# Gated delta net: the mask of the log decays and its identity in bfloat16

### Which function is being tuned?

```python
def step(S, xs):
    q_t, k_t, v_t, g_t, b_t = xs
    S = S * jnp.exp(g_t)[..., None, None]
    kv = jnp.einsum('bhk,bhkv->bhv', k_t, S)
    S = S + jnp.einsum('bhk,bhv->bhkv', k_t, (v_t - kv) * b_t[..., None])
    o_t = jnp.einsum('bhk,bhkv->bhv', q_t, S)
    return (S, o_t)
_, oT = jax.lax.scan(step, S0, (qT, kT, vT, gT, bT))
```

### Which lines change?

The constant mask `never` and the identity that it is multiplied with are copied once, at the start of the stage, into bfloat16 tiles by GpSimd, and the third product of `log_decays` reads these. The first two products stay in float32, and so does the PSUM bank.

```diff
+        ident16 = s.sb("ident16", [P, P], BF16)
+        never16 = s.sb("never16", [P, CT], BF16)
...
+        mask_ready = s.sem("mask_ready")
...
             nc.gpsimd.memset(eps[:], 1e-6).then_inc(eps_ready, 1)
+            nc.gpsimd.tensor_copy(ident16[:], c.ident[:]).then_inc(mask_ready, 1)
+            nc.gpsimd.tensor_copy(never16[:], k.never).then_inc(mask_ready, 1)
             nc.gpsimd.memset(E[:], 0.0).then_inc(E_cleared, 1)
...
                 nc.tensor.matmul(dst, k.same, Ug[:], start=True, stop=False)
                 nc.tensor.matmul(dst, c.ident[:], per_head(k.nG, u, CT), start=False, stop=False)
-                nc.tensor.matmul(dst, c.ident[:], each_head(k.never, CT), start=False, stop=True).then_inc(ring_ready, 1)
+                if u == 0:
+                    pe.wait_ge(mask_ready, 2)
+                nc.tensor.matmul(dst, ident16[:], each_head(never16[:], CT), start=False, stop=True).then_inc(ring_ready, 1)
```

### What did one profiled run look like?

One profiled execution on the slowest core, in us unless ns is written; L12 is line 12 of the kernel. 1 busy time (PEld: TensorE's weight loads), 2 busy tenths in 40 slices (PEclk: granted clock), 3 DMA queues, 4 the chain that ended last, 5 costly groups with the idle time before them and its releaser, 6 DMA issues. The chain is left out here.

```text
span 5478.3 us, 87855 instructions
## 1 busy us (share of the span) xinstructions
PE 4889.3 (89%) x37194; PEld 2798.0 (51%) x37194; DVE 2999.6 (55%) x5866; ACT 2192.4 (40%) x3522; POOL 1082.0 (20%) x671
## 2 busy tenths in 40 slices
PE   6979996999999999999999997477737999999897
PEld 3468885666666666666544443133324333333465
DVE  5767773555555555555400004699966666766350
ACT  5734342444444444444311112555512544445421
POOL 0155553011011011000000000488840000000021
PEclk9989998999999999999999998799978999999898
DMA  2221111000000000000200001000001000000123
GB/s 88 104 90 52 50 48 42 7 10 19 16 7 22 13 10 7 22 7 7 86 0 0 0 0 59 39 23 16 16 5 39 1 13 1 13 1 1 57 81 107
DMA packets 47691, 160.98 MB, mean 29 GB/s; under 512 B 7184, under 2 KB 19024, under 8 KB 38496
## 3 DMA queue, kind: packets, MB, share of 16 engines
q1 hardware_dynamic: 45776, 151.33, 7.7%
q0 software_dynamic: 1536, 4.20, 0.2%
HBM read 111.08 MB, written 44.43 MB: 28 GB/s over the span
## 5 line engine op out<-in xcount | busy, mean ns | idle before, releaser
L1483 DVE CUSTOM_DVE_ANT_0 ma_prob<-ma_ring,ma_mask 128x400 f32<-128x400 f32 (+1 forms) x1024 | 527.3, 572 | 261.4 <-PE ma_ring L1589 261.4
L1937 DVE TENSOR_REDUCE fa_part<-fa_ring 128x1 f32<-128x512 f32 x768 | 486.9, 682 | 219.9 <-PE fa_ring L2061 201.9
L1884 ACT ACTIVATE fa_prob<-fa_ring 128x512 f32<-128x512 f32 (+1 forms) x832 | 441.6, 598 | 406.3 <-PE fa_ring L2061 328.4
L2061 PE MATMUL fa_ring<-fa_K,fa_Q 32*128 32x512 f32 (+1 forms) x2048 | 530.7, 546 | 2.0
L1496 DVE COPY ma_PT<-ma_ring 128x512 f32<-128x512 f32 x512 | 341.9, 689 | 283.7 <-PE ma_ring L1599 283.5
L1599 PE MATMUL ma_ring<-ident,ma_prob 128*128 128x128 f32 (+1 forms) x3328 | 461.4, 280 | 6.7 <-ACT ma_prob L1442 6.7
L2081 PE MATMUL fa_ring<-fa_Qm,fa_K 32*128 32x512 f32 (+1 forms) x1664 | 457.7, 629 | 2.3 <-DVE fa_Qm L1954 2.3
L1613 PE MATMUL ma_pv<-ma_PT,ma_V 128*64 128x256 f32 (+1 forms) x3328 | 457.8, 393 | 0.0
L1409 POOL TENSOR_SCALAR ma_diag<-ident,ma_rtotal 128x128 f32<-128x128 f32 x256 | 149.7, 602 | 1533.6 <-DVE ma_rtotal L1501 1417.5
L2277 PE MATMUL ffn_mid<-ffn_hid,ffn_h 128*128 128x512 f32 x1024 | 441.5, 593 | 9.7 <-DVE ffn_hid L2241 6.3
L1599 PEld LDWEIGHTS ma_ring<-ident,ma_prob 128*128 128x128 f32 (+1 forms) x3328 | 356.9, 141 | 163.0 <-issue 104.5
(11 more groups left out here) (387 smaller groups left out, 7867.4 us busy)
## 6 DMA issues: line engine op xcount, KB each, us to landing
gd_rows<-gp_tile SPq DMA_DIRECT2D x16, 1024.0 KB, 4.2
gd_c_vg<-gd_rows SPq DMA_DIRECT2D x16, 1024.0 KB
moe_w<-in_moe_w SPq DMA_DIRECT2D x16, 1024.0 KB, 7.1
ma_w<-in_ma_w SPq DMA_DIRECT2D x32, 384.0 KB, 3.1
gd_rows<-gp_gate SPq DMA_DIRECT2D x16, 512.0 KB, 5.1
gd_c_qk<-gd_rows SPq DMA_DIRECT2D x16, 512.0 KB
ffn_h<-in_ffn_h SPq DMA_DIRECT2D x2, 4096.0 KB, 22.6
ma_ctxT<-in_ctxT SPq DMA_DIRECT2D x4, 1601.0 KB, 6.7
```

Of the source, the lines that this page charges most:

```text
L1483: nc.vector.tensor_tensor_reduce(prob[:, u % 2, t, h, k0:k0 + width], bank("S", u, t, n, h)[:, 0:width], mask[:, b % 2, half * 2 + t, k0:k ...
L1884: nc.scalar.activation(prob[0:n, (u * KT + kt) % PROBS, j, :], bank("scores", u, kt, j)[0:n, :], ACT.Exp, scale=SCALE).then_inc(p_ready, 1)
L1937: ins = nc.vector.tensor_reduce(part[:, u % 2, t, j, n:n + 1], src[:], AX, ALU.max)
L2061: last = nc.tensor.matmul(bank("chunk", u, i)[:, at * w:(at + 1) * w], Q[rows, b % 2, g, tile * P:(tile + 1) * P], K[rows, b % 2, g, k0:k0 ...
```

### How long did it take before?

| what | value |
|---|---|
| time, median of 3 executions | 5486.04 us (5484.14 to 5488.83) |
| span of the profiled execution | 5478.3 us |
| TensorE products busy | 4889.3 us, 89% |
| TensorE weight loads busy | 2798.0 us, 51% |
| VectorE busy | 2999.6 us, 55% |
| ScalarE busy | 2192.4 us, 40% |
| GpSimd busy | 1082.0 us, 20% |

### What happened to the run time?

Run time stayed within half a per cent, down by 0.20%.

The changed kernel took 5475.49 us (median of 13 executions, 5468.52 to 5490.53), beside 5486.04 us for the kernel before (13 executions). The ratio is 0.9980, with a 95% interval of 0.9972 to 0.9988: 10.6 us less.

The account below looks back on a forecast made before the run. TensorE was taken to bound the chunk stage, busy 155.8 of 160 us. Saving 0.65 us a chunk over 16 chunks gives 10.4 us, counted as 9.8 after small losses: 5476.2 us, range 5470 to 5482 us.

Parts of the forecast that it names:

- One bfloat16 record of 0.21 us in place of two float32 records of 0.43 us: Mask's product in log_decays: one record at one cycle a column, 0.21 us, replaces two at two cycles, 0.43 us each.
- 0.65 us a chunk, times 16, and nearly all of it kept: TensorE's queue in the chunk stage: 0.95 to 0.30 us a chunk, 10.4 us over 16 chunks, 9.8 us counted.
- losses without a row that prices them: Chunk stage: little of the 10.4 us should be lost, so 9.8 us was counted as the gain.
- The earlier exponentials do no harm, and TensorE's queue alone counts: Chunk stage: exponentials, which waited 2.31 us for log decays, move up with copies behind them; TensorE sets the pace.
- The copies cost nothing: Start of the stage: two small GpSimd copies fit in 4.6 us free before TensorE starts, adding no time.
- The way to a slower kernel: going from float32 to bfloat16 and back empties the array: Around the mask's product: 1.2 us instead of 0.95, adding 4 us, 5490 us; slower by over 0.2% had chance 0.04.

Follow-up runs that it names:

- the four kernels that handed them over late: 15 rounds: changed kernel with an unused float32 product ahead of the mask's 480.26 us, kernel before 478.31, changed kernel with float32 mask product 478.19, with four bfloat16 ones 476.81.
- the filler ahead of the mask: Changed kernel plus an unused float32 product of 384 columns ahead of the mask's product and its signal: 5478.90 us, ratio 0.9996 to the kernel before.

### Why was the prediction right, and where its sum was lucky?

The main cause is shown: the constant mask's product takes 0.31 us of TensorE's queue instead of 0.95 us in each of 16 chunks, in the middle of a stage in which TensorE is busy 97% of the time (155.82 of 160 us). From the gram products of the first chunk, which stand right behind the log decays in the queue, to those of the last there are 15 rounds. They went from 478.31 to 468.93 us: 9.4 us, of 15 x 0.64 = 9.6 us. When an unused float32 product of 384 columns was put into the changed kernel's queue behind the mask's product, so that the gram products came 0.96 us after the start of the mask's again, the 15 rounds took 478.53 us, and the gain was gone. This rests on the traces. The whole times alone can't tell these kernels apart: with the unused product the ratio to the kernel before was 0.9993 (0.9984 to 1.0002), and the change had 0.9980 (0.9972 to 0.9988) and, in a second comparison, 0.9988 (0.9979 to 0.9997).

- *One bfloat16 record of 0.21 us in place of two float32 records of 0.43 us.* Right. With the product done four times in a row the records stood 0.217 us apart in bfloat16 and 0.430 us in float32, at a granted clock of 1.00, the level of 2.4 GHz. This had been an estimate; no bfloat16 product was in the trace of before. The Trainium skill, in "TensorE: Matmul & The Clock Gate", section "Back-to-back issue gap", gives N / 2.4 + 2.5 ns as the gap of an isolated product at full clock, about 216 ns for 512 columns. The trace has 217 ns, and has it between four products in a row. The same section's sustained figure of about 131 ns for 512 columns does not hold here. The Trainium skill, in "FP8 and Floating Point Precision", section "TensorE Precision Notes", tells of four passes for true float32. The trace agrees in what a product costs, as four bfloat16 products took the 0.95 us of one in float32; it shows them as two records.
- *0.65 us a chunk, times 16, and nearly all of it kept.* Right: 0.64 us, and 9.4 of 9.6 us kept over 15 rounds. The forecast took 0.6 us off its 10.4 for losses without a row that prices them, so that this fits is luck. The forecast gain was 9.8 us; the median fell by 10.6 us beside one set of executions of the kernel before, and by 6.7 us beside another.
- *The earlier exponentials do no harm, and TensorE's queue alone counts.* Right, but for the first chunk. ScalarE's wait fell from 2.31 to 1.66 us, and by itself that brought next to nothing: with TensorE's queue as long as before, the 15 rounds took 478.53 us with the log decays handed over 0.65 us earlier, and 480.26, 478.31, 478.19 and 476.81 us in the four kernels that handed them over late. In the first chunk TensorE waits for GpSimd, which waits for the exponentials, and there the early handover alone shortened TensorE's wait from 7.6 to 7.0 us, with the queue as long as before. So in one chunk of the 16 it is the earlier exponentials that bring the 0.64 us, and not the shorter queue that the prediction names.
- *The copies cost nothing.* Right: 0.29 and 0.21 us on GpSimd, which was done 3.9 us before TensorE's first work of the stage. With the copies made and the mask's product left in float32 the 15 rounds took 478.19 us.
- *The way to a slower kernel: going from float32 to bfloat16 and back empties the array.* It did not occur. The bfloat16 record began 0.86 us after the float32 product's start ahead of it, as a float32 one did, and the gram products followed 0.31 us later; a full emptying would have cost 0.38 us, the record's length. The 0.09 us over 0.22 stood there before too, as 0.95 against 0.86.

The profiled executions differ by 11.6 us, and not all of it is the change. TensorE's first work of the stage, the turning of the keys, began 2.7 us earlier (304.12 to 301.45), which is scatter: in a second execution of the changed kernel it began at 305.16 us. From the keys to the gram products of chunk 0 it was 5.88 us before and 4.48 after, 1.4 us less, of which the mask's product explains 0.64. The rest goes with the granted clock, which stood at 0.50 at the start of the stage and rose sooner in the changed kernel's trace (4 us at 0.50 before, 2 us after, in stretches of 2 us): the longest record of the log decays' second product, which the change leaves alone, took 1061 ns before and 593 ns after. The second execution of the changed kernel had 5.18 us from the keys to the gram products, 0.70 us less than before. The 15 rounds gave 9.4 us. These make 13.5 us, and in sum 1.9 us were lost again in the later stages; where is open.

Where the prediction leaned on luck is the closeness of the whole time. The executions spread over 9 us for the kernel before and over 22 us for the changed one, as much as the gain or more; 5476.2 against 5475.49 us says less than the 9.4 us in the stage.

### What carries over to other kernels?

A constant that is exact enough in bfloat16 (a 0 or 1 matrix, a mask of 0 and a huge negative number) should be fed to TensorE in bfloat16, even in the middle of a float32 sum: here the product cost a quarter, and passing from float32 to bfloat16 and back cost nothing. What it brings is the slot that it frees times its count, if TensorE's queue is what sets the pace there; read that from the stage's busy time, and the slot from start to start of neighbours, not from the record's length, which went from 2 x 0.592 to 0.379 us and would have promised 0.8 us. For a gain of a fifth of a per cent compare the length of the stage in the two traces, between two instructions that both kernels have. It repeated within 0.5 us in the one case where a kernel was traced twice, and differed by up to 3.5 us between kernels whose slots were equal, where whole times of one kernel spread over up to 22 us. So a stage's gain of 9 us is clear of this noise, and one of 2 us would not be.

### What did the runs show of the hardware?

The weight load of 128x128 in bfloat16 took 98 ns, where the same identity in float32 took 190 ns; both lay behind a running product (the bfloat16 load began at 545.40 us, with a float32 record of 0.592 us), so it brought nothing here. The Trainium skill, "TensorE: Matmul & The Clock Gate", section "Weight-path perf modes — Fast Weight Load (FWL) and DoubleRow", tells of a faster load for full 128-column weights that aren't float32 and gives about twofold as measured. The 190 and 98 ns fit that, but no run here loads one type with the mode and without it, so that the mode is the cause is not shown.

Stages with equal slots for the mask differed by up to 3.5 us over 15 rounds (476.81 us with four bfloat16 products, 480.26 us with the filler ahead of the mask). Part of it stands in the waits of TensorE that nothing in the profile explains, here in the window of 310 to 790 us, with four bfloat16 products:

```profile
PE gd_c_lev L1076 <- issue: 1.5, 3, 1.1
PE gd_c_ring L1088 <- issue: 1.4, 3, 0.5
```

and with the filler ahead of the mask (columns: us in total, times, longest):

```profile
PE gd_c_ring L1088 <- issue: 3.1, 7, 0.8
PE gd_c_lev L1076 <- issue: 2.9, 3, 1.1
```

That is 2.9 against 6.0 us. What makes these gaps is open.
